# Loading an expert's add list earlier in the queue, and waiting for the adds of four experts back

### What does this kernel compute?

```python
logits = x2d @ gate_w.T
scores = sigmoid(logits); _, sel = top_k(scores, 4)
w = take_along_axis(softmax(logits), sel, axis=-1); w = w / w.sum(-1)
cw_large = zeros((T, 32)).at[rows, sel].add(w)
cw_small = zeros((T, 16)).at[rows, sel // 2].add(w)
# _moe, for the large and for the small experts:
g = einsum('th,ehi->eti', x, Wg); u = einsum('th,ehi->eti', x, Wu)
a = silu(g) * u * cw.T[:, :, None]
y = einsum('eti,eih->th', a, Wd)
x = x + large + 0.05 * small
```

### What was edited?

The load of `back` for expert x+1 is now issued in step x, directly behind the load of `idx` for expert x+3, and ahead of the weight loads of that step. Expert 0's is issued ahead of the first step. The wait in front of it is no longer for the weighting of expert x-2's first block of rows, but, for an expert e, for the adds of expert e-4 and all before it to have landed.

```diff
 def load_back(x):
-    sp.wait_ge(sg["y0_done"], x.e - 1 + CREDIT)
+    if not isinstance(x.e, int) or x.e >= 4:
+        sp.wait_ge(added, (x.e - 3) * (2 * DMA) + ADDED)
     sp.dma_start(back[x.ring][:, :, :], list_dram[bass.ds(x.e * REGION, 2 * P), :].rearrange(
         "(j p) o -> p j o", p=P), allow_slow_non_contiguous=True).then_inc(back_loaded[x.ring], DMA)
...
 for m in range(3):
     load_idx(Expert(0, m))
+load_back(Expert(0, 0))

 def step(x):
     nxt, nxt2, nxt3, last = x.ahead(1), x.ahead(2), x.ahead(3), x.ahead(-1)
     if nxt3 is not None:
         sp.wait_ge(sg["xT_full"], x.e + CREDIT)
         load_idx(nxt3)
+    if nxt is not None:
+        load_back(nxt)
     if nxt2 is not None:
         sp.wait_ge(sg["wlo_done"], x.e + 1 + CREDIT)
         load_gu(nxt2.e, raw_gu[x.par], gu_loaded[x.par])
...
         load_d(nxt.e, raw_d[nxt.par], d_loaded[nxt.par])
         if nxt.first_of_pair:
             load_cd(nxt.half, cd_loaded)
-    load_back(x)
```

### Where does the old version spend its time?

How to read it: one execution, slowest core, us unless ns; L and a number is a source line. 1 busy time by engine, 2 the same in 40 slices (tenths; PEclk the granted TensorE clock), 3 DMA queues, 4 the chain that set the end, 5 groups by cost and what they waited for, 6 DMA issues and landing times.

```text
span 653.6 us, 13994 instructions
## 1 busy us (share of the span) xinstructions
PE 571.4 (87%) x4734; PEld 489.1 (75%) x4735; DVE 422.0 (65%) x840; ACT 282.5 (43%) x464; POOL 254.3 (39%) x211
## 2 busy tenths in 40 slices
PE   4799998989898988506999999999999999999972
PEld 3486766758584847306999999999999999999961
DVE  2446666584858574485776686568777788775730
ACT  1332323122222312014666476547766667765520
POOL 5000030303031221234166665656565675565342
PEclk9899999999899989856999999999999999999988
DMA  8901221304030100166688987998889878789352
GB/s 239 265 8 41 77 60 59 111 4 115 0 115 0 48 16 17 40 171 179 183 198 241 241 219 184 222 257 188 211 208 230 246 209 218 220 193 241 78 143 27
DMA packets 94955, 93.47 MB, mean 143 GB/s; under 512 B 30589, under 2 KB 64381, under 8 KB 94928
## 3 DMA queue, kind: packets, MB, share of 16 engines
q1 hardware_dynamic: 81232, 76.26, 40.9%
q0 software_dynamic: 13696, 16.85, 13.4%
HBM read 85.66 MB, written 18.40 MB: 159 GB/s over the span
## 4 chain that ended last, share of the span: by engine, by line
PE 50%; issue 26%; DVE 8%; POOL 5%; DMA 5%; ACT 3%; SPq 1%; ACTq 0%; POOLq 0%; DVEq 0%
PE bank L943 12%; PE bank L905 11%; PE bank L917 5%; PE pair L917 5%; PE pair L905 5%; POOL list_scratch L567 3%; DMA xn<-in_L_attn_w_k_dram 2%; PE tpair L879 2%; PE tpair L679 2%; PE bank L706 2%; PE bank L737 2%; POOL rstd L516 1%; PE tpair L880 1%; DVE cgu_lo L1421 1%; ACT gu_hi L1080 1%
## 5 line engine op out<-in xcount | busy, mean ns | idle before, releaser
L604 POOL DMA_INDIRECT out_dram<-ctx_sb,back x64 | 127.7, 1995 | 113.5 <-DMA out_dram<-ctx_sb,back 52.2
L516 POOL TENSOR_TENSOR rstd<-vare,neghalf 128x1 f32<-128x1 f32 x24 | 13.5, 562 | 193.9 <-DVE vare L1177 193.5
L591 POOL DMA_INDIRECT ctx_sb<-xn_scratch,idx x64 | 71.0, 1110 | 34.0 <-issue 25.0
L905 PE MATMUL bank<-xT_hi,gu_hi 128*128 128x208 f32 x256 | 73.0, 285 | 2.5 <-DVE probs_buf L1437 2.5
L905 PE MATMUL bank<-xT_hi,gu_lo 128*128 128x208 f32 x256 | 70.8, 276 | 0.0
L905 PE MATMUL bank<-xT_lo,gu_hi 128*128 128x208 f32 x256 | 70.7, 276 | 0.0
L905 PEld LDWEIGHTS bank<-xT_hi,gu_hi 128*128 128x128 f32 x256 | 50.0, 195 | 3.3 <-DVE probs_buf L1437 2.6
L879 PE MATMUL tpair<-ident,ctx_sb 128*128 128x128 f32 x128 | 33.0, 319 | 19.5 <-DMA ctx_sb<-xn_scratch,idx 19.5
L905 PEld LDWEIGHTS bank<-xT_lo,gu_hi 128*128 128x128 f32 x256 | 49.7, 194 | 0.0
L905 PEld LDWEIGHTS bank<-xT_hi,gu_lo 128*128 128x128 f32 x256 | 49.7, 194 | 0.0
L567 POOL DMA_INDIRECT list_scratch<-entry,slot x32 | 31.8, 993 | 40.7 <-DVE slot L1308 31.0
(11 more groups left out here) (227 smaller groups left out, 1581.3 us busy)
## 6 DMA issues: line engine op xcount, KB each, us to landing
wvT<-in_L_ffn_Wd_dram SPq DMA_DIRECT2D x33, 256.0 KB, 4.7
wvT<-in_L_ffn_Wd_dram SPq DMA_DIRECT2D x66, 128.0 KB, 5.3
ctx_sb<-in_ctx_dram SPq DMA_DIRECT2D x8, 1024.0 KB, 5.2
wqT<-in_L_ffn_Wg_dram SPq DMA_DIRECT2D x17, 384.0 KB, 3.3
wqT<-in_L_ffn_Wu_dram SPq DMA_DIRECT2D x17, 384.0 KB, 4.2
wkT<-in_L_ffn_Wg_dram SPq DMA_DIRECT2D x16, 384.0 KB
wkT<-in_L_ffn_Wu_dram SPq DMA_DIRECT2D x16, 384.0 KB
woT<-in_L_ffn_cWg_dram SPq DMA_DIRECT2D x17, 256.0 KB, 4.1
```

The source lines that it names most:

```text
L516: nc.gpsimd.tensor_tensor(rstd[:, col:col + 1], vare[:, col:col + 1], neghalf[:, :], ALU.pow).then_inc(sig[f"{n}_rstd"], 1)
L591: return nc.gpsimd.indirect_dma_start(dst, None, xn_dram, bass.IndirectOffsetOnAxis(ap=at, axis=0), bounds_check=B * S - 1, oob_is_err=False)
L604: return nc.gpsimd.indirect_dma_start(of, bass.IndirectOffsetOnAxis(ap=at, axis=0), src, None, bounds_check=B * S - 1, oob_is_err=False, c ...
L905: last = nc.tensor.matmul(dst, lhsT(pw, c), xT[px][:, c, x.par, :], start=(c == 0 and n == 0), stop=(c == NC - 1 and n == 2))
```

### How fast was the old version?

| what | value |
|---|---|
| median of three runs | 659.35 us (658.59 to 660.88) |
| the profiled execution | 655.48 us, its span 653.6 us |
| TensorE busy, over the span | 571.4 us, 87% |
| VectorE, ScalarE, GpSimd busy | 422.0, 282.5 and 254.3 us |
| mean granted TensorE clock | 0.959 of full speed |
| indirect adds (line 604) | 64, 127.7 us busy, 113.5 us idle ahead of them |
| the list loads for the adds (line 459) | 32 of 2.0 KB, first issued at 302.5 us, last batch from 609.28 us |
| gate and up loads (line 437) | 384 KB each, 3.3 and 4.2 us from issue to landing (medians) |

### Did it help?

New time over old: 1.0117, so slower.

The changed kernel took 665.44 us (median of four runs, 663.42 to 667.27), the kernel before in the same session 658.97 us. The ratio is 1.0117, 95% interval 1.0075 to 1.0159: slower by 1.2%.

What follows compares the result with a forecast made beforehand. TensorE was taken to set the pace through the expert stage. From 659.35 us, 1.1 us gained at the end and 0.3 us lost to the wait gave 658.6 us, range 656.0 to 661.0.

Steps and rivals of the forecast that it cites:

- an earlier list brings nothing by itself: Expert stage: lists and weights arrive ahead of their readers, so loading the back list earlier gains no time.
- only the loads behind it matter: SyncE's queue: time can move only through what stands behind the back list load, in the loop the weight loads.
- a term for the wait: Loop: cost of the new wait holding up weight loads, 0 to perhaps 0.5 us in all; 0.3 us in the total.
- the wait holds the weights back by 4 to 10 us in odd steps: Loop, odd steps: gate and up weight loads start later, likeliest about 6 us, yet land 1 to 6 us early enough.
- the adds would land sooner: Loop: adds no longer share the DMA engines with the odd steps' weight loads; no separate gain in us given.
- let SyncE go near 609.5 us: Tail: SyncE, held until 614.15 by the last back load, is free near 609.5; overflow list some 4 us earlier.
- The way in which the end could gain: Tail: earlier overflow list shortens GpSimd's wait, removing the 1.21 us chain piece less a semaphore's 0.1: 1.1 us gained.
- The way to slower that was named: Loop: adds land late, weights meet gathers and adds; 15 odd steps lose 0.3 us or more each; about 663 us; slower 0.17.

Runs made afterwards that it cites:

- weights held back by compute: Kernel before, with step x's weight loads held back by compute events instead of adds; 665.64 us against 656.64 us, ratio 1.0124.

### Why was the prediction wrong?

Forecast were 658.6 us and a change within 0.3%; measured were 665.44 us and a loss of 1.2%.

The main cause: the load of the add list was put between the wait for the adds and the weight loads, so that its packets go out in the moment in which SyncE's weights and GpSimd's next adds start. Taking only the list's transfer behind the weights, with the wait left where the change has it, gave 656.76 us (ratio 0.9969 to the kernel before), and putting one unused list of the same 2 KB ahead of the weights, with the same wait, gave 663.32 us (ratio 1.0092). Neither half does it alone: the wait without a list behind it took 658.43 us (1.0030), a list ahead of the weights with a wait for one expert older took 656.08 us (0.9983).

- That an earlier list brings nothing by itself, and that only the loads behind it matter, was the step that failed. The sum had a term for the wait and none for the list's own transfer in its new place. 2 KB seemed nothing beside 768 KB of weights, but the list goes in 272 packets, and ahead of the weights, together with the wait, it cost 1.2%.
- That the wait holds the weights back by 4 to 10 us in odd steps, and that this stays hidden at a cost of at most 0.5 us, was half right. With the wait alone the loads went out 5 to 9 us late in odd steps until expert 25, and the loop took 284.7 us as before; the kernel as a whole took 1.8 us more. The forecast left out the even steps, in which SyncE also waited for adds (28 times and 141.3 us in all steps of the changed kernel), and took the delay for one that stays the same from step to step. With the list ahead it grew. The gate weights of expert 22 went out 14.6 us ahead of their reader before, 9.4 to 11.2 us ahead of it in three kernels that lost nothing in the loop (the wait alone, the list behind the weights, weights held back by compute), and 5.9 us ahead of it in the changed one. The small expert's up weights behind them then took 7.38 us to land, ScalarE waited 2.08 us for them, and TensorE idled 2.35 us for gathered rows.
- No term stood for TensorE's clock. Behind that idle time the granted clock was 0.50, 1.2 GHz and not 2.4, for 6.8 us, and TensorE was busy some 2.4 us longer over this pair of experts than before. That is about a third of the 6.7 us that the loop lost in the profiled execution.
- That the adds would land sooner, since they no longer share with the weights, was not borne out. They start together with the next weights now. From issue to landing they took 7.0 us at the median with the wait alone, 7.1 us with the list behind the weights, 7.4 us with the change, and 7.8 us with the second unused list; the kernel before has no such figure in its trace.
- The slack that these delays eat is that of the adds. From expert 13's adds to expert 27's it took 136.9 us before, and TensorE 138.5 us for as many steps (from the conversion for expert 16 to that for expert 30). With the list behind the weights it is 144.6 us, and the loop still keeps its time. With the list ahead it is 148.2 us for the adds and 145.2 us for TensorE, 6.7 us more than before. The output rows have two buffers, so TensorE can run ahead of the adds; that this is why a small lag of each step is free for long is my reading. The changed kernel's loop was level until 482 us, and the loss came behind that.
- At the end, the prediction let SyncE go near 609.5 us. It had seen that the new load no longer stands last, but not that step 30 now waits for expert 27's adds ahead of the last down weights. SyncE came free 13.6 us behind expert 30's first conversion, where it was 13.7 us before, and now had the down weights still to send, at 622.87. The overflow block's list went out at 629.44 in place of 617.76; 8.4 us of that were there already at expert 30's conversion. The rest behind the loop grew by 3.4 us in the profiled execution, where 1.1 us were to be won: after TensorE's last group of the last expert 4.46 us passed and not 1.21.
- The way in which the end could gain is right, and its size was too small. With the wait for one expert older the list went out at 613.12, and the rest shrank by 2.8 us, from 53.2 to 50.4. The 1.21 us wait is gone, and another 1.6 us come from the clock: the overflow block's first 40 matmuls took 6.37 us before, with 0.50 granted for 3.4 us of them, and 4.76 us with 1.00 granted throughout.
- The way to slower that was named, 0.3 us lost on ScalarE's read in each odd step, with 663 us, came close in time. ScalarE did wait for weights, 2.0 us in all with the wait alone, 7.6 us with the list behind the weights and 19.0 us with the list ahead. But TensorE lost its time in four pairs of experts and not in each, and most of it behind a read in an even step.

The Trainium skill, DMA: Bandwidth & Descriptors, section "Issuing engines are not separate DMA queues", says that transfers from SyncE and GpSimd run on the same 16 DMA engines and interleave. The adds' landing of 7.0, 7.4 and 7.8 us with no list, one list and one unused list started beside them fits that, though the ranges overlap and each figure is of one execution.

What stays open: whether the 272 packets or the half microsecond that SyncE takes to issue the list does the harm. In the changed kernel's chain the adds and the weights stand one behind the other: the adds' landing lets SyncE send the weights, and ScalarE waits for those. No run kept one and took away the other. The sizes in the loop and the 3.4 us behind it rest on one profiled execution of each kernel, and the kernel with the list behind the weights shows the same longer rest, 56.5 us, while its median is no longer than that of the kernel before.

### What carries over to other kernels?

A wait that stands ahead of loads in a queue ties these loads to whatever it waits for. If another engine waits for the same event, both bursts start together, step for step, and a small scattered transfer between the wait and the loads can use up the slack that the wait left. A delay that is hidden in one step need not be hidden in the twentieth, so ask whether it grows. Put the urgent large loads first and the small list behind them, or wait for one step older, which here cost nothing that could be measured (ratio 0.9983, 0.9959 to 1.0006) and shortened the end of the kernel by 2.8 us in its profiled execution. Cost a small load by its packets, not by its bytes, and ask at the last steps what a queue still has to wait for before the tail's first load.

### What did the runs show of the hardware?

- A list of 256 entries of 8 bytes, 2 KB, is 272 packets. One more of it in each of 31 steps, between the wait for the adds and the weight loads, took the ratio to the kernel before from 1.0030 to 1.0092; with the kernel's own list sent some 4 us later in the step, behind the weights, no loss was measured (0.9969).
- An indirect add of up to 128 rows of 2 KB lands 7.0 to 7.8 us after its issue at the median when weight loads are sent beside it; the shortest took 2.8 to 3.7 us.
- A stall of TensorE cost more than its idle time. When it had idled for 2.35 us in the loop, its granted clock was 0.50 (1.2 GHz and not 2.4) for 6.8 us, and the gate matmuls (128x208) took 415 ns at the median there, where they take 275 ns at 1.00.
